# VectorE's pairs of dependent instructions (statistics and their aggregate, reciprocal and product) with other VectorE work put between the two

## The edit

The three pairs are taken apart. The reciprocal (`inverse_sums`) now stands ahead of the first of the four maxima of group 2, and the product (`normalise`) behind it; the wait for `x1_done` of the batch before moves to the product. `bn_stats` of the first norm is now followed by `bn_stats` of the second, and after them stand the two `bn_aggr`. The wait on `v1_made` ahead of each `bn_aggr` is left out, and so is the early computation of the awaited count. In the last batches, which are written out, the pairs stay together. The instructions that do arithmetic are the same ones, as many as before.

```diff
--- before.py
+++ after.py
@@ -716,19 +716,12 @@
             batches(body)
 
         def vector(dve, steps):
-            def stats(src, b, s, st, mv, var, done):
-                dve.bn_stats(st[s % 2][:, :], src[:, :]).then_inc(var, 1)
-                ready = count(dve, b + 1)
-                dve.wait_ge(v1_made, 5)
-                dve.wait_ge(var, ready)
-                dve.bn_aggr(mv[s % 2][:, :], st[s % 2][:, :]).then_inc(done, 1)
-
             def stats_in(b, s):
                 dve.wait_ge(x_ld[s % 8], 16 * rounds(b, s, 8))
                 dve.bn_stats(st1[s % 2][:, :], xt[s % 8][:, :]).then_inc(var1, 1)
-                ready = count(dve, b + 1)
-                dve.wait_ge(v1_made, 5)
-                dve.wait_ge(var1, ready)
+
+            def moments_in(b, s):
+                dve.wait_ge(var1, b + 1)
                 dve.bn_aggr(mv1[s // 2 % 2][:, s % 2, :], st1[s % 2][:, :]).then_inc(stats1, 1)
 
             def norm_in(b, s):
@@ -771,13 +764,13 @@
                 dve.wait_ge(whi_done, n)
                 dve.tensor_tensor(lo, src, hi.bitcast(fp32), ALU.subtract).then_inc(wlo_done, 1)
 
-            def add_bias_and_max(b, s, g):
+            def add_bias_and_max(b, s, g, heads=range(GH)):
 
                 ready, used = count(dve, b + 1), count(dve, exps_in(g, b - 1))
                 dve.wait_ge(nbias_done, g + 1)
                 dve.wait_ge(s_done, ready)
                 wait(dve, exp_done[g], used)
-                for j in range(GH):
+                for j in heads:
                     dve.tensor_tensor_reduce(out=sc[s % 2][:, g, j, :], in0=s_ps[g][:, j, :], in1=nbias[:, g, j, :],
                                              scale=1.0, scalar=-LOWEST, op0=ALU.add, op1=ALU.min,
                                              accum_out=nmax[s % 2][:, g, j:j + 1]).then_inc(max_done[g], 1)
@@ -787,10 +780,12 @@
                 wait(dve, av_done, b - 1)
                 dve.tensor_copy(pT[s % 2][:, g, :, :], ring[1][:, :, :]).then_inc(pT_done[g], 1)
 
+            def inverse_sums(b, s):
+                dve.wait_ge(o2_done, b + 1)
+                dve.reciprocal(rinv[s % 2][:, :], o_heads[:, :, DK]).then_inc(rinv_done, 1)
+
             def normalise(b, s):
-                dve.wait_ge(o2_done, b + 1)
                 wait(dve, x1_done, b - 1)
-                dve.reciprocal(rinv[s % 2][:, :], o_heads[:, :, DK]).then_inc(rinv_done, 1)
                 dve.wait_ge(rinv_done, b + 1)
                 dve.tensor_tensor(att[s % 2][:, :].rearrange("p (h d) -> p h d", d=DK), o_heads[:, :, 0:DK],
                                   rinv[s % 2][:, :].rearrange("p (h o) -> p h o", o=1).to_broadcast([P, H, DK]),
@@ -798,7 +793,11 @@
 
             def stats_out(b, s):
                 dve.wait_ge(x1_done, b + 1)
-                stats(x1[s % 2], b, s, st2, mv2, var2, stats2)
+                dve.bn_stats(st2[s % 2][:, :], x1[s % 2][:, :]).then_inc(var2, 1)
+
+            def moments_out(b, s):
+                dve.wait_ge(var2, b + 1)
+                dve.bn_aggr(mv2[s % 2][:, :], st2[s % 2][:, :]).then_inc(stats2, 1)
 
             def parities():
                 dve.wait_ge(sh.ident_made, 1)
@@ -846,19 +845,27 @@
                 if isinstance(b, int) and b == B - 2:
                     steps.tokens_lo(0, 0)
                 if live(b - 1):
+                    inverse_sums(b - 1, s - 1)
+                if live(b + 1):
+                    add_bias_and_max(b + 1, s + 1, 2, range(1))
+                if live(b - 1):
                     normalise(b - 1, s - 1)
                 if live(b + 1):
-                    add_bias_and_max(b + 1, s + 1, 2)
+                    add_bias_and_max(b + 1, s + 1, 2, range(1, GH))
                 if live(b + 3):
                     keys(b + 3, s + 3)
                 if live(b + 6):
                     stats_in(b + 6, s + 6)
+                if live(b - 1):
+                    stats_out(b - 1, s - 1)
+                if live(b + 6):
+                    moments_in(b + 6, s + 6)
+                if live(b - 1):
+                    moments_out(b - 1, s - 1)
                 if isinstance(b, int) and b == -5:
                     parities()
                     first_ctx_lo()
                     weights_lo(1, wk_lo, wk_hi, wk_in)
-                if live(b - 1):
-                    stats_out(b - 1, s - 1)
                 if isinstance(b, int) and 3 <= b < 6:
                     shared_weight_parts(b - 3)
 
@@ -877,9 +886,11 @@
                 steps.hidden_lo(0, 0, 1)
                 steps.product(0, 2)
                 steps.hidden_lo(0, 0, 2)
+                inverse_sums(b, s)
                 normalise(b, s)
                 steps.product(0, 3)
                 stats_out(b, s)
+                moments_out(b, s)
                 steps.hidden_lo(0, 0, 3)
                 second_norm(b, s)
                 steps.product(1, 0)
```

## The computation

```python
def _layernorm(x, axis=-1, eps=1e-05):
    m = jnp.mean(x, axis=axis, keepdims=True)
    v = jnp.var(x, axis=axis, keepdims=True)
    return (x - m) / jnp.sqrt(v + eps)

# query, key: (128, 128, 256) float32; 16 heads of 16
q = (query @ Wq + bq).reshape(B, Lq, H, dk).transpose(0, 2, 1, 3)
k = (key @ Wk + bk).reshape(B, Lk, H, dk).transpose(0, 2, 1, 3)
v = (value @ Wv + bv).reshape(B, Lk, H, dk).transpose(0, 2, 1, 3)
scores = jnp.einsum('bhqd,bhkd->bhqk', q, k) / jnp.sqrt(jnp.float32(dk))
scores = scores + rel_emb[:, rel_idx][None]
attn = jax.nn.softmax(scores, axis=-1)
out = jnp.einsum('bhqk,bhkd->bhqd', attn, v)
...
x = x + _L0_xattn_ref(_layernorm(x, axis=-1), ctx_1024, ctx_1024, ...)
x = x + _L0_ffn_ref(_layernorm(x, axis=-1), ...)
```

## The kernel as it stood

| | us |
|---|---|
| time, median of 3 runs | 2647.42 (2646.6 to 2648.17) |
| the profiled execution's own time | 2646.57 |
| its span, first to last instruction | 2644.7 |
| TensorE busy in it | 2614.6 (99%) |
| VectorE busy | 1771.3 (67%) |
| ScalarE busy | 1508.2 (57%) |
| GpSimd busy | 1436.2 (54%) |

### Its profile

How to read it: one execution, slowest core, us unless ns; L and a number is a source line. 1 busy time by engine, 2 the same in 40 slices (tenths; PEclk the granted TensorE clock), 3 DMA queues, 4 the chain that set the end, 5 groups by cost and what they waited for, 6 DMA issues and landing times.

```text
span 2644.7 us, 64630 instructions
## 1 busy us (share of the span) xinstructions
PE 2614.6 (99%) x22036; PEld 2320.6 (88%) x22036; DVE 1771.3 (67%) x6667; ACT 1508.2 (57%) x3339; POOL 1436.2 (54%) x1561
## 2 busy tenths in 40 slices
PE   8999999999999999999999999999999999999998
PEld 7888888888888888888888888888888888888887
DVE  8999999999999976764444455545554555455553
ACT  7899999999999984333333333333333333333332
POOL 6777777777777740000000156666666666666664
PEclk9999999999999999999999999999999999999999
DMA  4333333333333324222222244444444444444443
GB/s 127 96 92 91 93 93 95 90 95 92 96 92 97 102 72 155 96 96 96 95 94 92 72 108 85 74 85 85 88 75 82 84 88 76 82 85 83 86 62 41
DMA packets 197403, 237.20 MB, mean 90 GB/s; under 512 B 20977, under 2 KB 167793, under 8 KB 196977
## 3 DMA queue, kind: packets, MB, share of 16 engines
q1 hardware_dynamic: 146848, 165.35, 20.2%
q0 software_dynamic: 49152, 67.14, 16.0%
q10 hardware_dynamic: 1104, 0.79, 0.1%
HBM read 130.44 MB, written 102.76 MB: 88 GB/s over the span
## 4 chain that ended last, share of the span: by engine, by line
PE 95%; DVE 3%; issue 1%; POOL 0%; DMA 0%; ACT 0%; SPq 0%; DVEq 0%; ACTq 0%
PE bank L1146 40%; PE high L1167 21%; PE high L459 8%; PE bank L435 5%; PE low L481 4%; PE low L399 4%; PE high L470 3%; PE low L413 3%; PE low L1131 2%; PE high L493 2%; DVE sc L781 1%; PE low L390 1%; PE low L424 1%; PE high L507 1%; POOL out L1090 0%
## 5 line engine op out<-in xcount | busy, mean ns | idle before, releaser
L1146 PE MATMUL bank<-xhi,whi 128*128 128x512 f32 x1536 | 605.2, 394 | 0.0
L1146 PE MATMUL bank<-xhi,wlo 128*128 128x512 f32 x1536 | 598.3, 390 | 0.0
L1146 PE MATMUL bank<-xlo,whi 128*128 128x512 f32 x1536 | 597.9, 389 | 0.0
L1090 POOL DMA_INDIRECT out<-yo,idx x256 | 422.5, 1650 | 296.5 <-DVE yo L1445 205.9
L1070 POOL DMA_INDIRECT inp<-normed_rows,idx x256 | 279.8, 1093 | 427.9 <-DVE xlo L1406 315.0
L1256 ACT ACTIVATE nbias<-bank 128x512 f32<-128x512 f32 x384 | 228.9, 596 | 439.1 <-PE bank L1146 439.1
L781 DVE CUSTOM_DVE_ANT_0 sc<-bank,nbias 128x128 f32<-128x128 f32 x2048 | 452.0, 286 | 13.5 <-PE bank L435 12.6
L1262 ACT ACTIVATE hhi<-nbias 128x512 fp32r<-128x512 f32 x384 | 242.9, 632 | 363.5 <-DVE nbias L1420 363.4
L1427 DVE TENSOR_TENSOR hlo<-nbias,hhi 128x512 fp32r<-128x512 f32 x384 | 265.9, 692 | 270.8 <-ACT hhi L1262 270.8
L1167 PE MATMUL high<-whi,hlo 128*128 128x256 f32 x1520 | 430.1, 283 | 0.0
L1167 PE MATMUL high<-wlo,hhi 128*128 128x256 f32 x1520 | 430.1, 283 | 0.0
(11 more groups left out here) (123 smaller groups left out, 4573.3 us busy)
## 6 DMA issues: line engine op xcount, KB each, us to landing
xt<-in_x SPq DMA_DIRECT2D x128, 128.0 KB, 2.2
ct<-in_ctx SPq DMA_DIRECT2D x64, 256.0 KB, 3.1
x_rows<-x SPq DMA_DIRECT2D x128, 128.0 KB, 2.7
normed_rows<-x SPq DMA_DIRECT2D x128, 128.0 KB, 1.7
normed_rows_transposed<-x2T SPq DMA_DIRECT2D x128, 128.0 KB, 1.8
inp<-normed_rows_transposed SPq DMA_DIRECT2D x32, 512.0 KB, 5.3
res<-x_rows SPq DMA_DIRECT2D x32, 512.0 KB, 4.9
out<-yo SPq DMA_DIRECT2D x32, 512.0 KB, 3.3
```

The costliest lines, as they stand in the source:

```text
L1090: pool.indirect_dma_start(out=out_rows, in_=yo[q % 2][:, r, :], in_offset=None, out_offset=bass.IndirectOffsetOnAxis(ap=idx_e[es][:, q * R ...
L1146: last = pe.matmul(bank[:, :], w[k][ws][:, c * F + f * P:c * F + (f + 1) * P], x[s][:, c, :], start=m == 0, stop=m == len(parts) - 1)
```

## A guess before measuring

TensorE was taken to bound the kernel where the change acts, so VectorE's saved 60 us would become waiting; 2647.4 less TensorE's own 1.5 us gave about 2646 us, forecast as 2646.0 us, between 2642.5 and 2649.5.

## On the chip

Change in run time: +0.21%.

The changed kernel takes 2652.57 us (median of 12 runs, 2651.28 to 2654.14), against 2647.21 us for the kernel before in the same comparison (12 runs). The ratio is 1.0021, with a 95% interval of [1.0013, 1.0029]: slower by 5.4 us. Its profiled execution took 2651.28 us, with a span of 2649.5 us, 4.8 us more than before.

What follows compares the result with a forecast made beforehand.

Steps and rivals of the forecast that it cites:

- TensorE bounds the attention half: Attention half: TensorE busy 299.52 of 300 us; VectorE, busy 286.48 us, waits 50 times for scores, 12.1 us in total.
- all its waits together are about 0.5 us: TensorE's waits in 300 us of the attention half; some 1.5 us over its roughly 930 us, plus filling and draining.
- the bubbles could be closed: VectorE's three dependent pairs: 0.47 us a batch to be had, 60 us over 128 batches, none on the end-setting path.
- the price: First bn_stats to its bn_aggr on VectorE: each statistics pair costs about 0.18 us more than independent work would.
- the product moves later by a maximum: VectorE's product behind one maximum: about 0.2 us later, less 0.11 us gained from the bubble after the reciprocal.
- The step that failed: Between the product's end and TensorE's transposes: a slack of 0.47 us was said to cover the product's later place.
- The strongest case against my forecast: Slack gone in most batches, TensorE waits 0.1 us in each: 13 us, 2660 us; chance of slower 0.07.

## Review

### Why the prediction was wrong

The main cause of the 5.4 us: VectorE's second norm (`tensor_scalar` from SBUF to SBUF, 0.40 us at best) and GpSimd's subtraction of the maxima (1.04 us) exclude each other: whichever goes first, the other waits (held norms end 0.15 us behind the subtraction; the subtraction takes up to 1.18 us when the norm goes first). Before the change, GpSimd's second subtraction started 0.126 us or more behind the norm wherever it fell into it, but for one case, and the norm went first. After it, in one batch of four, it starts 0.054 to 0.071 us behind and goes first. The norm is then held until GpSimd is done and lasts 1.25 us. The product that divides by the sums stands behind it on VectorE and comes late, and TensorE's transposes start 0.33 us late in every four batches, where the slack behind the product is only 0.51 us even without any hold. The waits that the profile shows for it grow from 1.2 to 5.8 us.

This is shown by giving the second norm a form that stays off the shared port (its output is then wrong, the sizes are the same). The changed kernel then takes 2638.89 us and the old order 2640.73 us. Both keep TensorE's own pace of 29.51 us for four batches (with the port in play 29.60 us before, 29.93 us after), and the order of the change is no longer slower but 1.8 us faster.

Point by point:

- That TensorE bounds the attention half and VectorE waits for it was right. TensorE was busy for 299.52 of 300 us, and VectorE's waits for the scores rose from 8.6 to 33.8 us between 100 and 900 us once its bubbles were gone.
- "So all its waits together are about 0.5 us" in 300 us was right as far as the busy time tells, but the end of a matmul is modelled, and short stalls don't show in it. Against TensorE's pace without the port (31 steps of 29.51 us are 914.8 us), the kernel before lost 6.1 us between its first and last logits, and the changed one 12.3 us.
- That the bubbles could be closed was right. From the first bn_stats to the second aggregate's end it is now 0.96 us instead of 1.30 us, 0.34 us less; I had 0.36 us for the two pairs. But the price was read as that of the dependence alone. With each bn_aggr back behind its own bn_stats and the second wait between them left out, the stretch took 1.16 us and the gap 0.03 us instead of 0.10 us. So 0.14 us came from that wait.
- That the product moves later by a maximum (0.2 us) less the saved bubble (0.11 us) was right in kind: 0.07 us, measured from the norm's end.
- The step that failed is the slack: "The product ends at 602.83 and TensorE's transposes, which wait for it, start at 603.30, so a slack of 0.47 us covers it". That slack was read in one batch, where the norm took 0.60 us. In the next batch it took 1.08 us, and over the kernel it ran from 0.40 to 1.24 us. The slack depends on this norm, hence on GpSimd, and it was treated as a constant. Across the batches of before it was 0.15 to 0.92 us, and where it was 0.15 us there was none left, since TensorE never started sooner behind the product. The longest norms mostly fell on the batch with the logits, where TensorE has about 0.77 us more to do.
- The strongest case against my forecast was named with nearly the right ingredients: the slack gone, TensorE waiting 0.1 us in each of most batches, 13 us, by VectorE running later or slowing GpSimd. In truth VectorE as a whole did not run later (it waits longer for the scores), and GpSimd slowed VectorE. The stall is 0.33 us in one batch of four and 0.05 us in another. Under half of the 13 us came, since the old order had its own losses. This case was given a chance of 0.07.

Each part of the change alone is slower too. With the statistics pairs taken apart alone the kernel takes 2654.64 us, with the reciprocal's pair alone 2651.59 us, against 2646.44 us for the kernel before. So the slowdown belongs to no single move; these orders settle in patterns of four batches with a pace of 29.9 us. Neither is a clean half, though: the first keeps a second wait between reciprocal and product, the second leaves out the wait between bn_stats and bn_aggr. In both, as in the whole change, the product ends 0.07 us later behind the norm than before. That adds to the stalls, and no run has the changed statistics without it. One more `bn_aggr` behind the two aggregates, work that nobody needs, brings the changed kernel to 2646.88 us, though its product is as late behind the norm, and the same instruction between the two leaves it at 2653.01 us. Not settled: why each order ends in its pattern. The runs show the patterns and what they cost, not a rule that would have foretold them.

### What to carry to other kernels

Before moving work on VectorE, look at the spread of each instruction's duration, not at its mean or at one batch: here a same-sized SBUF operation that took 0.40 us in one batch and 1.2 us in another was held by GpSimd, and the slack behind it was no constant. Where such an operation stands on the way to the engine that sets the pace, time saved beside it may buy nothing, and a small shift can go either way. Free it of the port first (here 5.7 us for the old order and 13.7 us for the new one were there, with a form that must still be made to compute the norm), then close the bubbles, which were worth 1.8 us here. And look at what stands in a bubble before reordering: leaving out one wait closed 0.07 us of the 0.10 us. To find stalls that the busy share hides, time a periodic instruction from one period to the next.

### What the runs showed of the hardware

- Who goes first is decided within a few hundredths of a microsecond, and not by the recorded starts alone. Counted over the six kernels with the port-taking norm, from 100 to 900 us: where GpSimd's subtraction started up to 0.081 us behind the norm's recorded start, GpSimd still went first, in all 48 cases, and the norm took 1.21 to 1.27 us. Where it started 0.114 us or more behind, the norm went first, in all 126 cases, and took 0.41 to 0.63 us. Nothing was seen between 0.081 and 0.114 us.
- A norm that had to wait ended 0.15 us behind the subtraction that held it (0.148 to 0.155 us in the changed kernel).
- On the port, 256 fp32 elements took 0.40 us at best; off it, with the accumulator, 0.53 to 0.54 us, plus 0.085 us for the read of the accumulator, which is hidden: the next instruction starts with it, 0.46 us behind the norm's start (on the port, 0.32 us at best). The slower form makes the faster kernel.
- With one semaphore wait between two dependent instructions of VectorE, the second starts 0.03 us behind the end of the first; with two waits 0.10 us. Reciprocal to product: 0.034 us with one wait (the kernel before), 0.104 us with two (the statistics pairs alone). `bn_stats` to `bn_aggr`: 0.103 us with two (the kernel before), 0.034 us with one (the reciprocal's pair alone); all medians. With another `bn_stats` between, enough of the bubble is left for one `bn_aggr` more: the extra one there delayed nothing.
